# The order of the exponential and the second-half copy on the scalar engine in three attention stages

## What was changed

In each step of the attention, ScalarE's copy of the second half of tile h-2 now stands after its exponential of tile h, where it stood ahead of it. No semaphore, buffer or operation is added or taken away, and the other engines' programs are the same.

```diff
                     if t == 6 and n >= 1:
                         act.wait_ge(s_av, QT * n)
                         act.copy(out_u[:, :], head_out[:, :]).then_inc(s_ou, 1)
-                    if 2 <= h < TILES * UNITS + 2:
-                        second_half(h - 2)
                     if n < UNITS:
                         act.wait_ge(s_low, h + 1)
                         act.activation(probs[t % HPG][:, :], probs[t % HPG][:, :], ACT.Exp, bias=low[n % 2][:, t:t + 1], scale=-1.0,
                                        accum_out=total[n % 2][:, t:t + 1]).then_inc(s_exp, 1)
+                    if 2 <= h < TILES * UNITS + 2:
+                        second_half(h - 2)
```

## The program it belongs to

```python
q = hidden @ Wq + bq
k = context @ Wk + bk
v = context @ Wv + bv
scores = einsum('bkgld,bksd->bkgls', q, k) * scale + mask
attn = softmax(scores, axis=-1)
out = einsum('bkgls,bksd->bkgld', attn, v)
```

## Baseline

| what | value |
|---|---|
| time before, median of 3 runs | 5843.48 us (5840.39 to 5851.93) |
| the profiled execution's own time | 5834.45 us |
| its span in the profile | 5832.7 us |
| granted TensorE clock, mean | 0.926 |
| busy share over the span: PE, DVE, ACT, POOL | 85%, 60%, 43%, 19% |
| busy in 300 us of the first attention stage (800 to 1100 us): PE, DVE, ACT | 294.29, 249.94, 238.63 us |
| granted TensorE clock in that stretch | 1.00 |

### Profiler output for the unedited kernel

The page is one execution under the profiler, slowest core; times in us unless marked ns, Lnnn a source line. Parts: engine busy times, 40 slices in busy tenths (PEclk is TensorE's granted clock), DMA queues, the critical chain, the costliest instruction groups (busy, mean ns, idle before and its releaser), DMA issues. The chain is left out here.

```text
span 5832.7 us, 95159 instructions
## 1 busy us (share of the span) xinstructions
PE 4940.5 (85%) x36256; PEld 3379.5 (58%) x36256; DVE 3498.7 (60%) x5063; ACT 2480.7 (43%) x4357; POOL 1095.4 (19%) x969
## 2 busy tenths in 40 slices
PE   8995999899879999799699999999676686776866
PEld 7884777578756666678566666666432332332322
DVE  2114888654447777454377777777638448367285
ACT  2113777622247777222377777777310111111101
POOL 2003000043230000442400000000324133132141
PEclk9997999999989999899899999999888898888888
DMA  5443333222243332232311111110120000000000
GB/s 208 151 149 111 86 88 87 80 87 87 73 118 86 73 88 51 95 98 80 109 19 26 36 26 31 26 22 17 46 85 0 0 0 0 0 0 0 0 0 29
DMA packets 193113, 345.02 MB, mean 59 GB/s; under 512 B 21616, under 2 KB 65008, under 8 KB 190160
## 3 DMA queue, kind: packets, MB, share of 16 engines
q1 hardware_dynamic: 192720, 339.53, 20.3%
HBM read 240.88 MB, written 98.57 MB: 58 GB/s over the span
## 5 line engine op out<-in xcount | busy, mean ns | idle before, releaser
L712 DVE CUSTOM_DVE_ANT_0 at_probs<-at_score,at_mask 128x1024 f32<-128x1024 f32 x1024 | 1252.9, 1224 | 599.9 <-PE at_score L561 515.7
L683 ACT ACTIVATE at_probs<-at_probs,at_low 128x1024 f32<-128x1024 f32 x1024 | 1183.4, 1156 | 23.6 <-DVE at_low L712 23.6
L571 PE MATMUL at_half<-at_ident,at_probs 128*128 128x128 f32 x8192 | 1103.9, 279 | 50.3 <-DVE at_probs_t L699 44.6
L571 PEld LDWEIGHTS at_half<-at_ident,at_probs 128*128 128x128 f32 x8192 | 926.2, 144 | 319.9 <-issue 277.0
L561 PE MATMUL at_score<-at_k_st,at_q_st 96*128 96x512 f32 (+1 forms) x2048 | 769.0, 458 | 169.4 <-issue 90.2
L670 ACT COPY at_probs_t<-at_half 128x512 f32<-128x512 f32 x1024 | 601.1, 587 | 611.9 <-PE at_half L571 611.4
L699 DVE COPY at_probs_t<-at_half 128x512 f32<-128x512 f32 x1024 | 703.1, 687 | 8.0 <-PE at_half L571 8.0
L588 PE MATMUL at_head_out<-at_probs_t,at_v 128*32 128x128 f32 x16384 | 655.4, 281 | 2.7 <-issue 2.2
L561 PEld LDWEIGHTS at_score<-at_k_st,at_q_st 96*128 96x128 f32 (+1 forms) x2048 | 316.0, 194 | 340.0 <-DVE at_low L712 137.9
L1392 PE MATMUL mix_bank<-mix_xn,mix_gather 128*128 128x512 f32 x512 | 330.7, 738 | 211.2 <-POOL mix_xn L1526 210.8
L588 PEld LDWEIGHTS at_head_out<-at_probs_t,at_v 128*32 128x32 f32 x16384 | 394.6, 110 | 166.8 <-issue 164.9
(11 more groups left out here) (218 smaller groups left out, 7435.9 us busy)
## 6 DMA issues: line engine op xcount, KB each, us to landing
at_k_st<-spill_k SPq DMA_DIRECT2D x96, 512.0 KB, 9.1
ff_w_fc<-in_w_fc SPq DMA_DIRECT2D x128, 256.0 KB, 2.7
ff_w_pr<-in_w_pr SPq DMA_DIRECT2D x128, 256.0 KB, 2.9
at_q_st<-spill_q SPq DMA_DIRECT2D x96, 256.0 KB, 4.3
spill_k<-kv_k_hi SPq DMA_DIRECT2D x72, 256.0 KB, 2.0
spill_k<-kv_k_lo SPq DMA_DIRECT2D x72, 256.0 KB, 2.3
spill_v<-kv_v_st SPq DMA_DIRECT2D x72, 256.0 KB, 2.0
at_v<-spill_v SPq DMA_DIRECT2D x32, 512.0 KB, 4.1
```

The costliest lines, as they stand in the source:

```text
L571: last = pe.transpose(half[s][:, c * P:c * P + P], probs[t % HPG][:, (4 * s + c) * P:(4 * s + c + 1) * P], ident[:, :])
L683: act.activation(probs[t % HPG][:, :], probs[t % HPG][:, :], ACT.Exp, bias=low[n % 2][:, t:t + 1], scale=-1.0, accum_out=total[n % 2][:, t ...
L712: dve.tensor_tensor_reduce(out=probs[t % HPG][:, :], in0=score[t % 2][:, :], in1=of, scale=1.0, scalar=3.0e38, op0=ALU.add, op1=ALU.min, a ...
```

## On the chip

Slower: a run takes 4.4% more time than it did.

The changed kernel takes 6105.09 us (median; 6100.98 to 6110.38) where the kernel before takes 5843.86: 261 us more, a ratio of 1.0445 (95% interval 1.0427 to 1.0464).

A forecast was written before the change was run, and what follows sets the result against it. TensorE was taken to set the pace at 2.21 us a tile; the late copy closes a two-tile chain of 2.55 us a tile. 0.34 x 1024 tiles adds about 350 us: 6195 us forecast, range 6110 to 6290.

The forecast's parts named there:

- its slack of 1 us: ScalarE's copy of tile h-2: had 1 us to spare before TensorE's next transposes; after the change, half a microsecond too late.
- The chain's length: Attention chain over two tiles, copy to copy: 4.82 us, with handovers and running-sum read about 5.1 us, 2.55 a tile.
- The pace before: Attention stages before the change: TensorE sets the pace at 2.21 us from one score start to the next.
- the multiplication by all 1024 tiles: Attention stages: a loss of 0.34 us charged to each of 1024 tiles, about 350 us.
- ScalarE and VectorE did not set the pace by their own work: Attention stages: ScalarE (1.15 + 0.59 us) and VectorE stay under the new period, so neither adds to it.
- the earlier exponential brought nothing: ScalarE's exponential, now ahead of the copy: brings nothing, as it is needed only two steps later.
- The strongest way to a time that isn't slower: Masking ends early, exponential fits ScalarE's 0.6 us wait, copy meets slack; near 5845 us; chance within 0.2% was 0.02.
- A loss of granted clock: TensorE: more gaps might lower its granted clock, adding some tens of microseconds.
- TensorE hardly waits: Attention step before the change: TensorE sets the 2.21 us pace and hardly waits in it.
- A price for each late copy: Follow-up rival: each late copy costs the same by itself, 0.25 us; no chance given.
- a full stop for each: One-in-four follow-up's chain theory: each late copy stops TensorE once, by 0.51 us, 130 us in all.
- ScalarE's idle time as such: Follow-up rival: ScalarE's idle time at the masking wait is the loss; exponential after copy leaves 6050 us or more.

## Looking back

### Why the direction was right and the time too high

**The main cause.** There is one PSUM buffer for the second transposed half, and the program lets TensorE write the next tile's half only when ScalarE has copied the last one out. Behind the exponential the copy comes too late, and a chain closes over two tiles: copy, transposes, weighing (a piece of the product with the values), scores, masking, exponential, copy. It takes 4.98 us in the trace of the changed kernel, where a pair of steps took 4.32 before; the transposes wait 328.0 us at their weight loads and 173.5 us at their matmuls for that copy. With the wait for the masking left ahead of the copy, but the exponential put back behind it, the kernel took 5843.42 us, the time of before: the exponential's 1.15 us in the chain is what costs 261 us.

**The slack.** The prediction said that the copy would miss its slack of 1 us by half a microsecond. That held: the step with the late copy takes 2.72 us where the steps before took 2.11 to 2.21.

**The chain's length.** It was put at 5.1 us from 4.82 us of durations and 0.28 us for handovers and the read of the running sum. It measured 4.98 us. The allowance was too large: the copy starts 1.15 us after the exponential's start, with the 0.19 us read of the running sum beside it and not ahead of it, and three of the handovers take 0.06 us or less.

**The pace before.** The prediction took 2.21 us, one step, for every tile. The steps alternate between 2.11 and 2.21, so a pair takes 4.32. The steady loss is thus 4.97 - 4.32 = 0.65 us a pair, 0.32 us a tile. That the sum had 0.34, so close, is luck in part: it took the chain 0.12 us too long and the pace before 0.10 us a pair too long, and the two cancel.

**The step that failed is the multiplication by all 1024 tiles.** It charged one steady step's loss, 0.34 us, to each of them, which gave 350 us. The pairs of a unit of 16 tiles don't lose the same. In the first attention stage, by the starts of the scores (us, medians over the units):

| pairs of tiles in a unit | before | after | loss |
|---|---|---|---|
| five steady pairs, each | 4.32 | 4.96 | 0.64 |
| the pair whose first step has no weighing piece | 4.54 | 5.18 | 0.64 |
| the pair with a block of four other transposes (of an older unit's output) in its first step | 4.83 | 4.96 | 0.13 |
| the pair with such a block in its second step | 4.96 | 5.48 | 0.52 |
| the whole unit | 35.94 | 40.45 | 4.51 |

The main exception is the pair with the block in its first step: the extra work falls into time that TensorE now waits anyway, so only 0.13 us is lost. With the block in the second step the wait stands in the step ahead of it and stays. The rows of such a pair, first of the kernel before:

```profile
935.24 0.73 PE L561 MATMUL at_score<-at_k_st,at_q_st 96*128 96x512 f32 x2
...
937.45 0.73 PE L561 MATMUL at_score<-at_k_st,at_q_st 96*128 96x512 f32 x2
...
939.79 0.66 PE L602 MATMUL at_turn<-at_ident,at_out_n 128*128 128x128 f32 x4
940.20 0.71 PE L561 MATMUL at_score<-at_k_st,at_q_st 96*128 96x512 f32 x2
```

and of the kernel after:

```profile
901.90 0.74 PE L561 MATMUL at_score<-at_k_st,at_q_st 96*128 96x512 f32 x2
...
904.62 0.73 PE L561 MATMUL at_score<-at_k_st,at_q_st 96*128 96x512 f32 x2
...
906.96 0.66 PE L602 MATMUL at_turn<-at_ident,at_out_n 128*128 128x128 f32 x4
907.38 0.71 PE L561 MATMUL at_score<-at_k_st,at_q_st 96*128 96x512 f32 x2
```

At 0.65 us a pair the 512 pairs would lose 333 us; at 4.5 us a unit the 64 units lose 288. The three attention stages grew by 265.4 us and the kernel by 261. The rest of the difference lies mostly in the second and third stage, where TensorE pauses for about 5 us once in every two units, in both kernels. Units there that no pause touches go from 35.9 to 40.4 us as in the first stage, but the mean loss of a unit is 195.4 / 48 = 4.07 us, so those around a pause lose less. How the pause and the late copies overlap was not taken apart.

**Points that held.** ScalarE and VectorE did not set the pace by their own work (their busy shares fell), and the earlier exponential brought nothing: there was little to gain, as the transposes' waits for the exponential were 8.3 us at the weight loads before and 5.3 us after. The strongest way to a time that isn't slower, an early end of the masking, did not happen: ScalarE waits 907.5 us for the masking ahead of its exponentials. A loss of granted clock, feared as an addition, did not come (0.929 in the mean against 0.926 before).

**One reading that was too simple.** "TensorE hardly waits" was not quite so. With the weighing put ahead of the transposes and the copies left early, the step fell to 2.06 us and the kernel to 5758.58 us. The trace of before fits this: VectorE's copy of the first half, which stands behind the masking, ends at 908.97, and the next transposes' weight load starts at 909.08 after 0.22 us of idle time that is booked as waiting for nothing:

```profile
908.28 0.69 DVE L699 COPY at_probs_t<-at_half 128x512 f32<-128x512 f32 x1
...
909.08 0.86 PEld L571 LDWEIGHTS at_half<-at_ident,at_probs 128*128 128x128 f32 x8 [0.22 <-issue]
```

This would be the same kind of chain on VectorE's side. That it is the reason was not shown, and how much of the 85 us it is was not measured apart.

**The order on ScalarE.** In the changed kernel the transposes of one tile end at 901.40, while their copy starts only at 902.84: it stands behind the exponential that started at 901.70 and takes 1.15 us. The Trainium skill's page "PSUM — Partial Sum Buffer", section "Engine vs sequencer instructions", says that ScalarE's queue is strictly first in, first out. The trace agrees.

**Rivals.** A price for each late copy is excluded by the kernel with only the odd steps' copies late: its steady pair takes 4.96 us, as much as with all of them late (6040.6 us in all). With one copy in four late the kernel took 5926.14 us, a loss of 82 us, nearer to one price for every copy (65 us) than to a full stop for each (130 us); but its late copies cost between nothing and 0.61 us, by the step that they stand in. ScalarE's idle time as such is excluded by the kernel in which the copy stands behind the wait for the masking and ahead of the exponential: there the copies wait 596.2 us for the masking, and it takes 5843.42 us, as before. Moving the weighing out of the chain, ahead of the transposes, brought the cost of the late copies from 261 us down to 83 us (5841.84 against 5758.58 us); in units that no pause touches it fell from 4.5 to 1.4 us a unit.

### What to carry to other kernels

Before reordering two instructions of an engine that looks half idle (43% busy here), follow the buffer that each one releases: with a single PSUM buffer, the copy that empties it is part of the writer's next step, and 1.15 us of other work ahead of it became 0.65 us on every steady pair of tiles. A late link is priced by the length of the chain that it closes, per turn of that chain, and steps in which the bottleneck engine has extra work must be counted apart, since they can hide the wait (0.13 us lost in one such pair here, but 0.52 in another). The Trainium skill's page "Perfetto Trace Analysis", section "Matmuls", advises rotating independent matmul groups through different PSUM banks so that one is emptied while the next is written. The waits for the one buffer here (328.0 us at the weight loads) fit that advice; a second buffer was not tried.

### What was not expected of the hardware

TensorE has pauses of about 5 us ahead of some scores in stages 2 and 3, in both kernels, which the trace puts down to nothing that it shows. The first row is of the kernel before, where the scores after the pause took 1.22 us in place of 0.73 us. TensorE does nothing from 1923.39 us to 1928.46. The granted clock was 1.00 (the level of 2.4 GHz) from 1923 to 1926 us, 0.50 (1.2 GHz) from 1928 to 1933 and 1.00 again from 1938. So the clock fell in the course of the pause, and the same matmuls ran slower right behind it.

```profile
1928.46 1.22 PE L561 MATMUL at_score<-at_k_st,at_q_st 96*128 96x512 f32 x2 [5.07 <-issue]
```

The second is of the kernel with each weighing piece one step later, ahead of the transposes, and the copies early:

```profile
703.25 0.65 PE L588 MATMUL at_head_out<-at_probs_t,at_v 128*32 128x128 f32 x5 [6.62 <-issue]
```

There such pauses came in the first stage as well, which took 622.3 us in place of 570.9 us although its steady step was shorter (2.06 against 2.16 us), while the other two stages gained (562.2 and 1157.1 us). With the weighing first and the copies late the stages took 647.1, 570.5 and 1213.6 us. The 83 us between these two kernels is thus a comparison with pauses in both: their pauses of over 2.5 us sum to 64 us in the first stage in either, and to 133 us (copies early) and 139 us (copies late) in the three stages. Where no pause falls, a unit of 16 tiles takes 33.8 us with the copies early and 35.2 us with them late. In the kernels before and after the change the pauses of stages 2 and 3 come once in every two units, which is one turn of the loop in TensorE's program; what causes them stays open.
